# Where the gather indices of the next batch are written: a Pool copy between two batches, or a SyncE transfer one batch ahead

**Profiler page.** How to read it: one execution, slowest core, us unless ns; L and a number is a source line. 1 busy time by engine, 2 the same in 40 slices (tenths; PEclk the granted TensorE clock), 3 DMA queues, 4 the chain that set the end, 5 groups by cost and what they waited for, 6 DMA issues and landing times.

```text
span 5732.0 us, 109329 instructions
## 1 busy us (share of the span) xinstructions
PE 4695.1 (82%) x21799; PEld 3488.3 (61%) x21800; DVE 4035.9 (70%) x7800; ACT 2555.1 (45%) x6983; POOL 3213.7 (56%) x3264
## 2 busy tenths in 40 slices
PE   5979999988879799988999788899899983229990
PEld 3467777777744677777777446777677762217660
DVE  4568888777878688788888787788787878800008
ACT  0155655555610565565555115555565653302210
POOL 2167777777711777777777117777777761140004
PEclk9999999999989899999999899999999995559995
DMA  5477777777733777777777338777777763321214
GB/s 156 146 227 231 231 230 228 230 227 229 227 115 133 233 229 229 229 232 231 230 228 218 116 131 244 229 228 232 229 229 229 231 201 110 113 92 60 90 50 132
DMA packets 555951, 1091.15 MB, mean 190 GB/s; under 512 B 92317, under 2 KB 353869, under 8 KB 555872
## 3 DMA queue, kind: packets, MB, share of 16 engines
q0 software_dynamic: 246976, 814.13, 47.3%
q1 hardware_dynamic: 301696, 269.65, 15.7%
q10 hardware_dynamic: 7200, 6.56, 0.3%
HBM read 969.02 MB, written 122.43 MB: 190 GB/s over the span
## 4 chain that ended last, share of the span: by engine, by line
POOL 39%; issue 26%; PE 16%; DVE 13%; DMA 3%; POOLq 1%; DVEq 1%; ACT 1%; SPq 0%; ACTq 0%
POOL s_ring L869 37%; PE psQ L1047 4%; PE psQ L608 4%; PE psT L622 2%; PE psA L622 2%; DMA s_ring<-kv_dram,s_idxb 2%; PE psA L1131 2%; PE psQ L1075 1%; DVE s_ring L1371 1%; DVE s_ring L1372 1%; DVE s_W L1334 1%; DVE s_zr L1335 1%; DVE s_W L1331 1%; DVE s_W L1330 1%; DVE s_W L1329 1%
## 5 line engine op out<-in xcount | busy, mean ns | idle before, releaser
L869 POOL DMA_INDIRECT s_ring<-kv_dram,s_idxb x2640 | 2872.6, 1088 | 902.4 <-issue 768.1
L1075 PE MATMUL psQ<-s_qring,s_OH 128*128 128x264 f32 x5280 | 1508.0, 412 | 163.0 <-DVE s_prod L1422 143.4
L1131 PE MATMUL psA<-s_W,s_G 128*128 128x272 f32 x5280 | 1509.7, 412 | 96.8 <-DVE psA L1506 92.2
L1416 DVE TENSOR_TENSOR s_prod<-psQ,s_ring 128x1024 f32<-128x1024 f32 x660 | 806.8, 1222 | 687.7 <-DMA s_ring<-kv_dram,s_idxb 490.0
L1075 PEld LDWEIGHTS psQ<-s_qring,s_OH 128*128 128x128 f32 x5280 | 963.2, 197 | 337.6 <-issue 189.7
L1131 PEld LDWEIGHTS psA<-s_W,s_G 128*128 128x128 f32 x5280 | 917.6, 194 | 243.8 <-issue 135.9
L916 ACT ACTIVATE s_G<-s_iota_r,s_ndl 128x128 f32<-128x128 f32 x2640 | 882.3, 392 | 12.9 <-PE psA L1055 10.7
L1431 DVE TENSOR_REDUCE s_alpha<-s_prod 128x32 f32<-128x1056 f32 x660 | 827.1, 1253 | 23.8 <-DVE s_prod L1422 0.3
L969 ACT ACTIVATE s_acc<-psA x1320 | 517.7, 392 | 726.2 <-PE psA L1118 703.6
L1495 DVE TENSOR_TENSOR s_W<-s_ring,s_PP 128x1024 f32<-128x1024 f32 x660 | 806.5, 1222 | 36.9 <-PE psA L1131 15.0
L931 ACT ACTIVATE s_OH<-psG 128x512 f32<-128x512 f32 x660 | 394.0, 597 | 611.1 <-PE psG L1064 609.5
(11 more groups left out here) (235 smaller groups left out, 4477.7 us busy)
## 6 DMA issues: line engine op xcount, KB each, us to landing
s_qring<-qx_dram SPq DMA_DIRECT2D x1320, 132.0 KB
s_ring<-kv_dram,s_idxb POOLq DMA_INDIRECT x2640
qx_dram<-s_ring POOLq DMA_DIRECT2D x75, 521.0 KB, 4.3
kv_dram<-s_ring POOLq DMA_DIRECT2D x75, 512.0 KB, 3.2
s_G<-qx_dram SPq DMA_DIRECT2D x75, 257.0 KB, 2.8
s_res<-res_dram SPq DMA_DIRECT2D x165, 64.5 KB
slots_dram<-s_prod POOLq DMA_DIRECT2D x16, 512.0 KB, 9.6
s_ring<-in_w SPq DMA_DIRECT2D x16, 512.0 KB, 4.6
```

The source lines that it names most:

```text
L869: pool.indirect_dma_start(kv[:, an.r, t, :], None, kv_dram, bass.IndirectOffsetOnAxis(ap=idxb[:, an.r, t:t + 1], axis=0)).then_inc(kv_in[a ...
L1075: last = pe.matmul(psQ[:, j, 0:QW], OH[:, j, :], qring[:, 2 * x.i + h, :], start=True, stop=True)
L1131: last = pe.matmul(here, G[:, q.r, q.i * J + j, :], W[:, q.half, j, :, :].rearrange("p h w -> p (h w)"), start=False, stop=True, skip_grou ...
L1416: dve.tensor_tensor(prod[:, :, :, 0:HD], split(psQ[:, :, 0:D]), split(kv[:, x.r, x.tiles, 0:D]), ALU.mult).then_inc(s["k_used"], 1)
```

**Old kernel.**

| what | value |
|---|---|
| time, median of 2 runs | 5731.53 us |
| profiled execution: its time, its span | 5733.96 us, 5732.0 us |
| TensorE (PE) busy | 4695.1 us, 82% |
| DVE busy | 4035.9 us, 70% |
| Pool busy | 3213.7 us, 56% |
| ScalarE (ACT) busy | 2555.1 us, 45% |
| chain that ended last | Pool 39%, issue 26%, PE 16%, DVE 13%, DMA 3% |

**Task.**

```python
q = (x @ p['Wq'] + p['bq']).reshape(n, heads, d)
k = (x @ p['Wk'] + p['bk']).reshape(n, heads, d)
v = (x @ p['Wv'] + p['bv']).reshape(n, heads, d)
e = (edge_attr @ p['We']).reshape(-1, heads, d)
kj = k[src] + e
vj = v[src] + e
alpha = jnp.einsum('ehd,ehd->eh', q[dst], kj) / jnp.sqrt(jnp.asarray(d, x.dtype))
m = jax.ops.segment_max(alpha, dst, num_segments=n)
ex = jnp.exp(alpha - m[dst])
denom = jax.ops.segment_sum(ex, dst, num_segments=n)
w = ex / (denom[dst] + EPS)
out = jax.ops.segment_sum(w[:, :, None] * vj, dst, num_segments=n)
```

**Patch.** SyncE writes the indices of batch b+1 into `idxb` while it goes through the loads of batch b, after two of the eight query loads; before that it waits until the four quads of batch b-1, which read the same half of `idxb`, have landed. Pool waits for that transfer instead of making the copy.

```diff
+        idx_in = [sem(f"idx_in_{r}") for r in range(2)]
...
+                def next_indices(old, new):
+                    if old is not None:
+                        for i in range(QB):
+                            sp.wait_ge(kv_in[old.r][i], (old.use + 1) * (16 * J))
+                    sp.dma_start(idxb[:, new.r, :], srcV[:, ds(new.B * T, T)]).then_inc(idx_in[new.r], 16)
+
                 def body(quad, batch):
-                    an = batch(0)
+                    an, old, new = batch(0), batch(-1), batch(1)
                     if an is None:
+                        if new is not None:
+                            next_indices(None, new)
                         return
                     steps = [Step(quad(i), h) for i in range(QB) for h in range(2)]
                     for i, x in enumerate(steps):
+                        if i == 2 and new is not None:
+                            next_indices(old, new)
                         b = block_of(sp, x)
...
                         pool.wait_ge(s["v_used"], x.n + 1)
                         if i == 0:
-                            held(pool)
-                            pool.tensor_copy(idxb[:, an.r, :], srcV[:, ds(x.t, T)]).then_inc(s["idx_done"], 1)
-                            pool.wait_ge(s["idx_done"], an.g + 1)
+                            pool.wait_ge(idx_in[an.r], (an.use + 1) * 16)
                         held(pool)
```

**Forecast.** Pool's gather train was taken to bound the edge stages; removing the copy saves 118 us (5,614 us), cut to about 100 us for slot waits, with stretching to either side: 5,632 us, range 5,590 to 5,710.

**Outcome.** Change in run time: -2.5%.

The changed kernel takes 5589.41 us (5587.46 to 5591.35, 2 runs) against 5731.53 us: the ratio is 0.9748, with a 95% interval from 0.9725 to 0.9772. The profiled execution has a span of 5585.8 us, 146.2 us less than before.

A forecast was written before the change was run, and what follows sets the result against it.

The forecast's parts named there:

- Pool's train as the bound: Edge stages: Pool's gathers, 0.946 us at the median with about 0.30 us between two, set the time; DVE waits.
- The detour: Copy between two batches on Pool: 1.02 us between gathers against about 0.31 us, 0.71 us per batch, about 118 us.
- second loop: Weighting frees ring slots 0.83 us before Pool's copy; after gaining 0.71 us per batch Pool waits there in some batches.
- the prediction's example: One batch start: weighting ended at 2005.74, Pool came to the copy at 2006.57, 0.83 us later.
- Stretched gathers: Pool's gathers: mean 1.088 against median 0.946 us, about 375 us in all; alignment with DVE's work shifts to either side.
- the likely gain: About 100 us for the whole kernel, a little less than the 118 us from the copy's removal.
- The strongest way to a slower time: TensorE waits 1.5 us per batch for six held-back query loads: 248 us against 118 us saved, about 5,860 us.

**Why the prediction was wrong.**

The main cause, shown: in the edge stages Pool's train of gathers sets the time, and the change took the copy and the wait behind it out of that train. The trains of the three layers (from the start of a layer's first gather to the end of its last) went from 3818.7 to 3670.6 us, 148.1 us, while the span fell by 146.2 us: 114 us of it between the gathers, 34 us in them. With the copy put back beside SyncE's transfer the kernel took 5809.55 us; with no indices moved at all (each batch then gathers rows by the indices of the first two) and SyncE's loads in their old order it took 5567.71 us; the kernel before took 5741.94 us beside both. So it is the copy's absence, not SyncE's work, that gives the gain.

- **Pool's train as the bound: right.** In the changed kernel Pool sat idle for 852.1 us ahead of its gathers, 815.6 us of it ordinary gaps, and with the copy merely taken out the trains shrank by 171 us and the span by 173 us. In the two kernels and six variants the span less the trains lies between 1909.6 and 1922.1 us, while the trains differ by 420 us. That places the gains in the edge stages, but would hold whoever sets the pace there: it holds as well with the weighting cut to a quarter, where the chain that ended last has only 8% on Pool.
- **The detour, 0.71 us in each of 165 batches, 118 us: right.** In the trace of the kernel before, 162 detours within the trains (the other three copies stand ahead of a layer's first gather) hold 33.4 us of copies and 131.7 us behind them, 1.02 us each; in the changed kernel an ordinary gap of 0.305 us stands there. That is 162 x 0.714 = 116 us. The time between gathers fell by 114 us in all.
- **The deduction of about 18 us for a second loop, Pool running up against the release of ring slots: wrong.** Pool's waits for a weighting are 16.1 us in the changed kernel and were 12.6 us ahead of the old copies, so the gain did not turn into waits. The 0.83 us by which Pool came after the release in the prediction's example is no slack that a gain uses up: the gather ahead was held up by that very weighting (shown below). The loop shows as waits only where the stretching is gone: with the weighting cut to a quarter, Pool waited 186.5 us for slots.
- **Stretched gathers (mean 1.088 against a median of 0.946 us), left at zero because their alignment might shift to either side: the step that failed most.** The gathers took 33.7 us less. "I take about 100 us as the likely gain" left out this term and took 18 us from the first; 116 and 34 us were there. The range ended at 5,590 us, 0.6 us above the measured median.
- **The strongest way to a slower time, TensorE waiting for the query loads that SyncE holds back: did not happen.** TensorE waited 11.8 us for query loads in the whole execution, after 11.7 us before. Those loads cost something elsewhere. Rows land later behind them: from the end of a quad's last gather to a score product that waited for it, the median went from 3.07 to 3.63 us, and back to 3.25 us with the indices sent after the eighth load. With Pool's copy still in place, SyncE's part made the kernel 1.1% slower (0.9 to 1.4%). What it costs the changed kernel is open: with the indices sent last the ratio to the kernel before was 0.9711 (0.9681 to 0.9741), against 0.9748 (0.9725 to 0.9772).

What stretches a gather can be seen in a timeline of the changed kernel (start, duration, instruction, idle before):

```profile
1013.58 1.25 DVE L1440 TENSOR_REDUCE s_alpha<-s_prod 128x32 f32<-128x1056 f32 x1
1014.20 0.95 POOL L878 DMA_INDIRECT s_ring<-kv_dram,s_idxb  x1 [0.30 <-issue]
1014.75 1.22 DVE L1504 TENSOR_TENSOR s_W<-s_ring,s_PP 128x1024 f32<-128x1024 f32 x1
1015.46 1.33 POOL L878 DMA_INDIRECT s_ring<-kv_dram,s_idxb  x1 [0.30 <-issue]
...
1019.46 1.22 DVE L1504 TENSOR_TENSOR s_W<-s_ring,s_PP 128x1024 f32<-128x1024 f32 x1
1019.59 1.90 POOL L878 DMA_INDIRECT s_ring<-kv_dram,s_idxb  x1 [0.30 <-issue]
```

The gather at 1014.20 starts during the reduction and takes its 0.95 us, although the weighting begins in its middle. The one at 1015.46 starts while the weighting runs and ends at 1016.79, 0.82 us after the weighting's end at 1015.97; the one at 1019.59 ends at 1021.49, 0.81 us after 1020.68. An early start in the weighting costs almost 1 us, a late one nearly nothing; only a gather that began within about 0.04 us of the weighting's start mostly kept its 0.95 us. Over the whole trace 566 gathers are stretched in this way, and they hold 334 us beyond 0.946 us each (528 gathers and 367 us in the kernel before). Before the change 361 gathers began in the first 0.4 us of a weighting, after it 255, while those that began at 0.6 to 0.8 us, where the loss is 0.37 us, rose from 64 to 215.

In the kernel before, the example from which the prediction took its second loop is such a place (the weighting of 2004.52 ended at 2005.74):

```profile
2005.21 1.35 POOL L869 DMA_INDIRECT s_ring<-kv_dram,s_idxb  x1 [0.30 <-issue]
2006.57 0.20 POOL L865 COPY s_idxb<-s_srcI 128x16 int32 x1
```

The gather ends 0.82 us after the weighting that frees the next slot, because that weighting held it up. Of 159 batch starts that wait for an earlier weighting, 37 look like this in the kernel before and 96 in the changed one. At these places the gathers stretch, and Pool does not wait for the slot.

With a quarter of the weighting (three quarters of the values left at zero) and the rest of DVE's time spent in a reduction, the gathers' mean fell from 1.075 to 0.952 us and the kernel to 5397.33 us: the weighting is the cause of the stretching, shown. The length of the operation is not what counts: the 28 gathers of the changed kernel that start under DVE's other multiply of two SBUF operands, 0.27 us long, end 0.82 us after it as well (mean 1.00 us), while the score product, as long as the weighting but with one operand in PSUM, leaves them at 0.947 us. Why the gathers fall at better places without the copy is not shown. The shift came without SyncE's transfer too (mean 1.075 us with no indices moved), but it is no fixed gain: in the changed kernel the gathers took 935 and 940 us in the first two layers and 964 us in the third, where they had taken 960, 957 and 956 us.

The Trainium skill, "SBUF — State Buffer", section "SBUF: two separate sides", says that VectorE and GpSimd share a pair of SBUF ports under an exclusive lock, and that a VectorE operation with two SBUF inputs takes it against a GpSimd operation which reads SBUF. By that rule a gather that starts under the weighting has to wait, and the trace agrees, with the 0.82 us above. The section also has the first to start hold the pair for its whole instruction; here a weighting and a gather that started before it run side by side without either getting longer (0.95 and 1.22 us at 1014.20 and 1014.75), and the measurement decides. The weighting got clearly longer only where the two began almost together: 1.24 us (mean of 42) with the gather less than 0.05 us ahead.

TensorE's granted clock over the span rose from 0.924 to 0.937, from 0.97 to 0.99 within the trains, so nearly all of them at the higher of its two levels, with TensorE busy for 90% of the trains before and 92% after. It is not the cause: with Pool copying one batch ahead the trains had 0.99 too and the kernel took 5647.33 us, and with that copy waited for on the spot 0.99 and 5694.60 us.

**What to carry to other kernels.**

Where one engine issues a steady train of transfers and that train is the bound, a short operation that is waited for on the spot costs its whole round trip, here 1.02 us for a copy of 0.20 us, once per batch; another queue can do it a batch ahead. Add up the train itself (busy time and the time between) for each version: here train and span moved together to within 13 us in eight kernels. What the engine's idle time inside the train is put down to then tells whether that engine sets the pace. And compare an operation's mean with its median: a gather at 1.088 against 0.946 us held 375 us, more than twice what the change brought. That is not all to be had: with 324 us of stretching gone from the changed kernel the trains shrank by 198 us, as Pool then waited for slots. What a stretched operation collides with is found by setting the starts of the stretched ones against the other engines' instructions.

**What the runs showed of the hardware.**

- A gather's issue on Pool that starts while DVE multiplies two SBUF operands ends 0.82 us after that operation (median in every kernel here), so it loses up to 1 us under the weighting of 1.22 us. A DVE reduction with one SBUF operand, or a multiply as long as the weighting with its other operand in PSUM, does not hold it up (0.95 us).
- A small copy on Pool is held up as well: 0.20 us between two batches, 0.77 to 0.87 us at the median in the middle of a batch, where most copies met the weighting; those ended 0.05 us after it.
- A wait of Pool for its own copy costs far more than the copy: the next gather began 0.81 us (median) after the copy's end when it was waited for, 0.16 us after it when it was not.
- Query loads sent in a burst behind the gathers delayed the gathers' rows by about 0.4 us: 3.63 us from a quad's last gather to the score product that waited for it, 3.25 us with the order of the loads put back.
